# Keys of two chunks ahead of the values, one feature product per gap, and reciprocals spread by DMAs in SBUF, in a linear-attention layer on eight cores

## The chip, the cores and the metric

One Trainium2 chip, eight cores, all running the same program, each on one of the eight sequences of the batch (2048 tokens of 1024 numbers). The cores exchange nothing. The time of a run is the device time of the slowest core in microseconds (us); less is better.

## What is computed

```python
x = x + attn(layernorm(x))        # linear attention, 16 heads of 64, 64 random features
x = x + ffn(layernorm(x))         # 1024 -> 4096, relu, -> 1024

def attn(x):
    q, k, v = split_heads(x @ w_qkv.T)
    phi = lambda z: exp(z @ rf.T / 8 - norm(z))          # norm over the 64 numbers of a head
    kv  = sum over tokens of phi(k) v                    # 64 x 64 per head
    den = phi(q) . (sum over tokens of phi(k)) + 1e-6
    return concat_heads(phi(q) kv / den) @ w_out.T + b_out
```

`layernorm` subtracts the mean over the 1024 numbers of a token and divides by the root of the variance plus 1e-5; it has no weights. The sums over tokens need every key and value of the sequence before the first query can be finished.

## The kernel before

The layout is features on partitions and tokens along the row, and tokens are worked on in four chunks of 512. All products take bf16 and add up in float32. TensorE's program is one list written out by hand, in slots. A slot is a group of eight 512-column products that fills one PSUM bank (`keys`, `values`, `queries`, `out_proj`), and there are eight slots per chunk and kind. Small products of other stages stand in the gaps between slots. `keys_half` makes the same group in two halves of 256 tokens, so that it can start on half a chunk.

The order is k0, v0, k1, v1, k2, v2, k3, v3, then q0 to q3, then the output projections o0 to o3, and last the FFN (`ffn_up`, `ffn_down`). The big groups rotate over three PSUM banks (PA and half of PB). The other five banks serve features, statistics and norms: `RB`, four banks, and `B7`, one bank.

**First layer norm.** `stats1` sums the tokens and their squares (made by `x_squares`, line 890) with a matrix of ones. ScalarE squares and copies (`small_stats`, lines 662 to 670), VectorE subtracts (`variance`, 897), ScalarE takes Ln and Exp. `bcast` (220, 222) spreads mean and reciprocal deviation over 128 partitions, ScalarE copies them (`mean_rstd`, 679), and VectorE subtracts and multiplies (`normalise`, 907 and 910). Only then can the chunk's first key group start.

**Queries.** `query_features` (363) puts four feature products in a row into the four `RB` banks, and ScalarE takes the exponentials out of them into `q_p` (766). `denominators` (373) writes the sums for all heads to `B7`. VectorE adds (956) and takes reciprocals into `r_b` (964): 32 rows of use, two heads each, in partitions 0 to 3, 32 to 35, 64 to 67 and 96 to 99. `expand` (388) spreads each of these rows over the 64 partitions of its head by four products with a matrix of ones, again into `RB`, and VectorE multiplies `q_p` by it (`scale`, 973). A chunk takes two times four such products. `out_proj` then reads `q_p`, and VectorE adds bias and the old x into `x2` (`residual`, 980), which empties the bank.

**Second layer norm.** The same as the first, on `xb`, a bf16 copy of `x2` by ScalarE; its squares are one VectorE operation of 4096 elements a chunk (`ln2_squares`, 985), and `ln2_normalise` (993, 996) makes `u2`, which the FFN reads.

**Queues.** GpSimd (POOL) issues the loads that turn float32 into bf16, in this order: tokens of chunk 0, key weights in eight pieces, constants, value weights, tokens of chunk 1, and later the rest. SyncE (SP) loads the tokens again for the residual (1211), and stores the output (1230). Both queues run in order.

Of the kernel before, what the change touches and what calls it, by code (L numbers as in the profile page):

```python
# [19 lines left out]
NC = T // CT  # L20
# [7 lines left out]
    "dve_init", "act_init",  # L28
# [6 lines left out]
    "pe_ex", "dve_at",  # L35
    "pe_out", "dve_x2", "act_xb", "dve_lsq", "dve_lsub", "dve_u2",
# [4 lines left out]
    + tuple(f"d_xr{c}" for c in range(NC)) + ("d_w1a", "d_w1b", "d_w2a", "d_w2b")  # L41
# [3 lines left out]
N_INIT = 23  # L45
WARM = 28


def build_nc():
# [12 lines left out]
    csth = dram("csth", [128, 576])  # L62
# [3 lines left out]
    with ExitStack() as es:  # L66
# [34 lines left out]
        k_c = at("k_c", 4096, BF16, r_x2)  # L101
        kp_c = at("kp_c", 4096, BF16, r_x2 + 8192)
        v_c = at("v_c", 4096, BF16, r_x2 + 16384)
        kpre = [at(f"kpre{i}", 1024, F32, r_x2 + 24576 + 4096 * i) for i in range(2)]
        xin = [at(f"xin{i}", 4096, BF16, r_x2 + 32768 + 8192 * i) for i in range(2)]
        xsq = at("xsq", 4096, BF16, r_x2 + 49152)
        ksq = at("ksq", 4096, BF16, r_x2 + 57344)
# [4 lines left out]
        q_p = [at(f"q_p{i}", 4096, BF16, off) for i, off in enumerate((r_t, r_t + 8192, r_wo))]  # L112
# [7 lines left out]
        warm = at("warm", 512, BF16, r_t)  # L120
        cst = new("cst", 8, F32)
        bias = new("bias", 48, F32)
        cb = new("cst_bf", 576, BF16)
# [3 lines left out]
        zst = [new(f"zst{i}", 256, BF16) for i in range(3)]  # L127
# [8 lines left out]
        kvt = new("kvt", 1024, BF16)  # L136
        lq = new("lq", 512, F32)
        r_e = [new(f"rE{i}", 512, F32) for i in range(2)]
        r_d = new("rD", 512, F32)
        r_b = [new(f"rB{i}", 512, BF16) for i in range(2)]  # L140
        assert place["at"] <= base + size, place["at"] - base - size
# [4 lines left out]
        selx = cb[:, 320:576]  # L146
# [9 lines left out]
        B7 = BANK[7]  # L156
        UP = [PB, PA]
# [9 lines left out]
        SLOTS = [("k", 0), ("v", 0), ("k", 1), ("v", 1), ("k", 2), ("v", 2), ("k", 3), ("v", 3),  # L167
                 ("q", 0), ("q", 1), ("q", 2), ("q", 3), ("o", 0), ("o", 1), ("o", 2), ("o", 3)]
        EMPTIED = {"k": "act_k", "v": "act_v", "q": "act_q", "o": "dve_x2"}

        def slot_no(kind, c):
            return SLOTS.index((kind, c))

        def big_bank(kind, c, g):
            return BANK[(8 * slot_no(kind, c) + g) % 3]

        def big_before(kind, c, g):
            n = 8 * slot_no(kind, c) + g - 3
            if n < 0:
                return None  # L180
            k, cc = SLOTS[n // 8]
            return EMPTIED[k], 8 * cc + n % 8 + 1

        def at_count(c, p):
            return 8 * c + p + 1

        LN1 = [(0, 0, 1), (0, 1, 1), (1, 0, 1), (1, 1, 1), (2, 0, 2), (3, 0, 2)]
        UNIT = {(c, h): n for n, (c, h, w) in enumerate(LN1)}

        def mr_no(c, h):  # L190
            return 2 * c + h

        def pe_prog(t):
# [18 lines left out]
            def stats1(c, h, w):  # L212
                for hh in range(h, h + w):
                    t.wait_ge(S[f"d_x{c}{hh}"], 16)
                t.wait_ge(S["dve_xsq"], 2 * c + h + w)
                stats(xin[c % 2], xsq, [(hh, xin_view) for hh in range(h, h + w)])

            def bcast(unit, z, h):
                t.wait_ge(S["act_r"], unit + 1)
                t.matmul(B7[:, 0:HT], sel[:, 128 * h:128 * h + 128], zst[z][:], start=True, stop=True,  # L220
                         skip_group_check=True)
                t.matmul(B7[:, HT:512], sel[:, 256 + 128 * h:384 + 128 * h], zst[z][:], start=True,
                         stop=True, skip_group_check=True).then_inc(S["pe_bc"], 1)

# [4 lines left out]

            def keys_half(c, j, h):  # L230
                if c == 0 and h == 0:
                    t.wait_ge(S[f"d_wk{j}"], 16)
                if h == 0:
                    free("k", c, j)
                if j == 0:
                    t.wait_ge(S["dve_u"], 2 * (2 * c + h) + 1)
                for dc in range(8):
                    if j == 0 and dc == 4:
                        t.wait_ge(S["dve_u"], 2 * (2 * c + h) + 2)
# [6 lines left out]
            def keys(c, j):  # L246
                free("k", c, j)
                if j == 0:
                    t.wait_ge(S["dve_u"], 2 * (2 * c + 2))
# [5 lines left out]
            def values(c, g):  # L255
                r, s4 = divmod(g, 4)
                if c == 0 and s4 == 0:
                    t.wait_ge(S[f"d_wv{r}"], 16)
                free("v", c, g)
# [6 lines left out]
            def key_norms(c):  # L266
                if c == 0:
                    t.wait_ge(S["d_cst"], 16)
                t.wait_ge(S["dve_ksq"], 8 * c + 8)
                t.wait_ge(S["act_mr"], mr_no(c, 1) + 1 if c == 0 else 2 * min(c + 2, 4))  # L270
                if c > 0:
                    t.wait_ge(S["dve_ssb"], c)
                for s4 in range(4):
                    for p in range(8):
                        i = t.matmul(B7[:, s4 * 16:(s4 + 1) * 16],
                                     ksq[:, p * 512 + s4 * 128:p * 512 + (s4 + 1) * 128],
# [4 lines left out]
            def key_features(c, s4):  # L281
                t.wait_ge(S["act_k"], 8 * c + 8)
                if 4 * c + s4 > 0:
                    t.wait_ge(S["dve_kpre"], 4 * c + s4)
                for p in range(8):
                    i = t.matmul(PC[:, p * 128:(p + 1) * 128],  # L286
                                 k_c[:, p * 512 + s4 * 128:p * 512 + (s4 + 1) * 128], rf2,
# [1015 lines left out]
```

## Time and profile before

| | us |
|---|---|
| median of 3 runs | 787.88 (787.29 to 787.93) |
| the profiled execution | 790.77 |
| its span, slowest core (core 4) | 789.2 |
| spans of the other cores | 784.0 to 786.3 |
| TensorE busy in that span | 740.1 (94%) |
| VectorE, ScalarE busy | 255.7, 221.5 |

All times below are on core 4 and count from the start of its span, so they belong to the 789.2 us, not to the median. The stages follow from the first group of each kind: first key product at 20.96 us, first values at 41.06, queries from 180.3, output projections from 258.4, FFN from 338.98 to the end. In the timeline, a number in brackets is how long the engine sat idle just before, and who released it.

### The profile page before, as it was taken

The numbers are of one execution on the slowest core, as the hardware profiler recorded it, in microseconds if no ns is written. First come the engines' busy times: TensorE is split into PE (matmuls) and PEld (weight loads), VectorE is DVE, ScalarE is ACT, GpSimd is POOL, SyncE is SP. The second block draws the span as 40 slices with busy tenths as digits, with TensorE's granted clock in tenths as the row PEclk, the third lists the DMA queues.
The fourth block names the chain that finished last, engine by engine and source line by source line (L and its number), as shares of the span: only waits on it lengthen the run. The fifth ranks groups of instructions, "written<-read, shape, count | busy, mean of one in ns | idle before, by whom it ended". The sixth has DMA issues, their size and how long they took to land.

```text
span 789.2 us, 10503 instructions; the slowest of 8 cores (784.0 to 789.2 us)
## 1 busy us (share of the span) xinstructions
PE 740.1 (94%) x4104; PEld 355.5 (45%) x4178; DVE 255.7 (32%) x327; ACT 221.5 (28%) x330; POOL 21.0 (3%) x43
## 2 busy tenths in 40 slices
PE   5897898999997989789999999999999999999998
PEld 2655554555432334234444444444444444444443
DVE  3434525231424778644310301302203103103013
ACT  1353344444555542344022021031030130220210
POOL 4001000000000000000000000000000000000000
PEclk9998999999999999989999999999999999999999
DMA  8992910003460760000004060022240032603114
GB/s 122 163 153 34 157 26 2 1 1 86 129 107 1 127 193 2 0 1 1 1 1 93 14 107 0 2 53 54 36 71 1 1 57 50 106 29 141 46 54 160
DMA packets 16576, 46.99 MB, mean 60 GB/s; under 512 B 1168, under 2 KB 9488, under 8 KB 13712
## 3 DMA queue, kind: packets, MB, share of 16 engines
q0 software_dynamic: 5616, 29.51, 22.8%
q1 hardware_dynamic: 10912, 16.80, 6.2%
q8 instruction: 35, 0.57, 0.3%
q14 instruction: 13, 0.11, 0.0%
HBM read 67.43 MB, written 8.39 MB: 96 GB/s over the span
## 4 chain that ended last, share of the span: by engine, by line
PE 88%; DVE 6%; issue 3%; ACT 2%; DVEq 0%; ACTq 0%
PE PA L195 30%; PE PB L195 22%; PE PD L195 14%; PE PC L195 14%; DVE xin L907 1%; PE PA L491 1%; PE PD L201 1%; PE PC L286 1%; DVE u L910 1%; DVE q_p L973 1%; ACT q_p L766 1%; DVE xb L993 1%; DVE x L980 0%; PE PB L296 0%; DVE xsq L890 0%
## 5 line engine op out<-in xcount | busy, mean ns | idle before, releaser
L195 PE MATMUL PB<-u,w1g 128*128 128x512 bf16 x501 | 116.6, 383 | 6.9 <-DVE u L996 6.1
L195 PE MATMUL PA<-u,w1g 128*128 128x512 bf16 x500 | 115.0, 379 | 0.6
L195 PE MATMUL PD<-h_sb,w2g 128*128 128x512 bf16 x503 | 115.1, 379 | 0.5
L195 PE MATMUL PC<-h_sb,w2g 128*128 128x512 bf16 x501 | 115.0, 379 | 0.6
L857 ACT ACTIVATE h_sb<-PB,bias 128x1024 bf16<-128x1024 f32 x32 | 35.6, 1113 | 278.7 <-PE PB L195 278.7
L1137 DVE TENSOR_TENSOR x<-x,PC 128x1024 f32<-128x1024 f32 x24 | 29.3, 1222 | 193.0 <-PE PC L195 193.0
L195 PEld LDWEIGHTS PB<-u,w1g 128*128 128x128 bf16 x512 | 50.5, 99 | 67.7 <-issue 9.0
L195 PEld LDWEIGHTS PC<-h_sb,w2g 128*128 128x128 bf16 x512 | 50.0, 98 | 60.5
L195 PEld LDWEIGHTS PD<-h_sb,w2g 128*128 128x128 bf16 x512 | 50.0, 98 | 60.5
L195 PEld LDWEIGHTS PA<-u,w1g 128*128 128x128 bf16 x512 | 50.0, 98 | 59.9 <-issue 0.4
L857 ACT ACTIVATE h_sb<-PA,bias 128x1024 bf16<-128x1024 f32 x32 | 35.6, 1113 | 69.7 <-PE PA L195 69.7
L195 PE MATMUL PA<-u,wk_bf 128*128 128x256 bf16 (+1 forms) x260 | 44.9, 326 | 6.3 <-DVE u L910 6.0
L1137 DVE TENSOR_TENSOR x<-x,PD 128x1024 f32<-128x1024 f32 x24 | 29.3, 1222 | 52.9 <-PE PD L195 52.9
L195 PE MATMUL PA<-q_p,wf 128*128 128x512 bf16 x171 | 42.0, 389 | 4.0 <-DVE x L980 2.5
L195 PE MATMUL PA<-u,wq_bf 128*128 128x512 bf16 x165 | 38.7, 379 | 0.3 <-issue 0.2
L195 PE MATMUL PA<-wv_bf,u 128*128 128x512 bf16 x163 | 38.6, 379 | 0.3
L195 PEld LDWEIGHTS PA<-u,wk_bf 128*128 128x128 bf16 x264 | 26.6, 104 | 20.6 <-issue 8.0
L1145 DVE SCALAR_TENSOR_TENSOR ostg<-PC,bias,x 128x1024 f32<-128x1024 f32 x8 | 10.3, 1284 | 72.8 <-PE PC L195 72.8
L918 DVE TENSOR_TENSOR ksq<-k_c 128x512 bf16<-128x512 bf16 x32 | 13.6, 425 | 57.1 <-ACT k_c L686 57.1
L195 PEld LDWEIGHTS PA<-q_p,wf 128*128 128x128 bf16 x176 | 16.9, 100 | 25.2 <-issue 8.0
L925 DVE SCALAR_TENSOR_TENSOR kpre<-PC,cst,nke 128x1024 f32<-128x1024 f32 x16 | 20.5, 1284 | 19.4 <-PE PC L286 19.3
L195 PEld LDWEIGHTS PA<-u,wq_bf 128*128 128x128 bf16 x168 | 16.0, 98 | 19.5 <-issue 1.2
(124 smaller groups left out, 630.2 us busy)
## 6 DMA issues: line engine op xcount, KB each, us to landing
x<-xh SPq DMA_DIRECT2D x8, 1024.0 KB, 12.0
w1g<-w POOLq DMA_DIRECT2D x8, 1024.0 KB, 9.5
w2g<-w POOLq DMA_DIRECT2D x8, 1024.0 KB, 12.8
outT<-ostg SPq DMA_DIRECT2D x15, 512.0 KB, 2.7
xin<-xh POOLq DMA_DIRECT2D x8, 512.0 KB, 15.7
wk_bf<-wk POOLq DMA_DIRECT2D x8, 256.0 KB, 15.9
wv_bf<-wv POOLq DMA_DIRECT2D x2, 1024.0 KB, 28.9
wq_bf<-wq POOLq DMA_DIRECT2D x2, 1024.0 KB, 23.1
```

Source lines behind the costliest of these rows:

```text
L195: return t.matmul(out, lhsT, rhs, start=k == 0, stop=k == n - 1)
L201: i = t.matmul(B7[row + 32 * h:row + 32 * h + 32, 0:HT], ones[:], view(src, dc, h), start=dc == 0, stop=dc == 7, skip_group_check=True)
L286: i = t.matmul(PC[:, p * 128:(p + 1) * 128], k_c[:, p * 512 + s4 * 128:p * 512 + (s4 + 1) * 128], rf2, start=True, stop=True, skip_group_c ...
L491: t.matmul(BANK[0], warm[:, 0:128], warm[:], start=True, stop=True)
L766: s.activation(out=q_p[c % 3][:, p * 512:(p + 1) * 512], in_=RB[p % 4], func=AF.Exp, scale=cst[:, ONE8_COL:ONE8_COL + 1]).then_inc(S["act_ ...
L857: s.activation(out=h_sb[:, (n % 8) * 1024:(n % 8 + 1) * 1024], in_=UP[n % 2][:], func=AF.Relu, bias=b1s[:, g * 4 + n % 4:g * 4 + n % 4 + 1 ...
L907: v.tensor_sub(xq, xq, mr[n % 2][:, None, 0:HT].broadcast_to([128, 4, HT])).then_inc(S["dve_sub"], 1)
L910: v.tensor_mul(uq, xq, mr[n % 2][:, None, HT:512].broadcast_to([128, 4, HT])).then_inc(S["dve_u"], 1)
L918: v.tensor_mul(ksq[:, j * 512:(j + 1) * 512], a, a).then_inc(S["dve_ksq"], 1)
L925: v.scalar_tensor_tensor(out=kpre[s4 % 2].ap().rearrange("p (a f) -> p a f", a=16), in0=PC.ap().rearrange("p (a f) -> p a f", a=16), scala ...
L1137: v.tensor_add(xs, xs, pv).then_inc(S["dve_acc"], 1)
L1145: v.scalar_tensor_tensor(out=ostg[k % 4].ap().rearrange("p (c t) -> p c t", c=2), in0=pv, scalar=b2s[:, j:j + 1], in1=xs, op0=OP.add, op1= ...
```

## The change

Three things, in one rewrite of the attention's half of the program.

**Keys of two chunks first, from mean-free tokens.** The order becomes k0, k1, v0, v1, k2, v2, k3, v3. For chunks 0 and 1 the mean alone is taken first (`mean_sums`, `mean_out`), `centre` writes tokens minus mean to `u`, and the keys are made from these. The variance is summed from ScalarE's squares of the centred tokens (`centred_squares`, `var_sums`, `rstd_out`) while key groups run. The reciprocal deviation is multiplied into the keys as VectorE takes them out of PSUM (`keys` in VectorE's program) and into `u` later (`rescale`), before the values need it. Key squares of these chunks move to ScalarE. The first piece of the key weights comes in float32 by SP's queue and is turned to bf16 by ScalarE. The tokens of chunk 1 are loaded ahead of the value weights. The row of products that warms TensorE up falls from 28 to 13.

**One feature product in each gap.** `query_feature(c, p)` stands after each slot, in place of fours. The folding products move one chunk earlier. The squares of the second layer norm move from VectorE to ScalarE, in eight pieces, and `stats2` of chunks 0 to 2 now all stand among the projections.

**Reciprocals spread by DMAs.** `expand` is gone. SP issues 16 DMAs per chunk, each reading one 1 KB row of `r_b` and writing it to 64 partitions of a new tile `rbc`; `scale` reads `rbc` in SBUF instead of PSUM.

```diff
-            def expand(c, r):
-                t.wait_ge(S["dve_rec"], 2 * c + 2)
...
-                for g in range(4):
-                    t.matmul(RB[g], selx[32 * g:32 * g + 32, r * 128:(r + 1) * 128],
-                             r_b[c % 2][32 * g:32 * g + 32, :],
-                             start=True, stop=True).then_inc(S["pe_ex"], 1)
...
+            def spread(c):
+                q.wait_ge(S["dve_rec"], 2 * c + 2)
+                if c > 0:
+                    q.wait_ge(S["dve_at"], 8 * c)
+                for p in range(8):
+                    for hh in range(2):
+                        row = 32 * (p % 4) + 2 * (p // 4) + hh
+                        q.dma_start(out=rbc[64 * hh:64 * hh + 64, p * 512:(p + 1) * 512],
+                                    in_=r_b[c % 2][row:row + 1, None, :].broadcast_to([1, 64, 512])
+                                    ).then_inc(S["d_rb"], 16)
...
+            def scale(c, p):
+                if p == 0:
+                    v.wait_ge(S["d_rb"], 256 * (c + 1))
+                    v.wait_ge(S["pe_den"], c + 1)
+                qv = q_p[c][:, p * 512:(p + 1) * 512]
+                v.tensor_mul(qv, rbc[:, p * 512:(p + 1) * 512], qv).then_inc(S["dve_at"], 1)
...
+            def centre(c, h):
...
+                v.tensor_copy(zm[h][0:32, :], BU[h][0:32, 0:HT]).then_inc(S["dve_zm"], 1)
+                v.wait_ge(S["pe_bm"], n + 1)
...
+                v.tensor_copy(mt[h][:], BU[h][:, 0:HT]).then_inc(S["dve_mt"], 1)
...
+                for q in range(2):
+                    v.tensor_sub(uv[:, 4 * q:4 * q + 4, :], xv[:, 4 * q:4 * q + 4, :],
+                                 mt[h][:, None, :].broadcast_to([128, 4, HT])).then_inc(S["dve_cen"], 1)
+
+            def keys(c, j):
...
+                v.tensor_mul(k_c[c][:, j * 512:(j + 1) * 512], big_bank("k", c, j),
+                             rt[c][:]).then_inc(S["dve_k"], 1)
...
             def out_proj(c, j):
                 free("o", c, j)
-                if j == 0:
-                    t.wait_ge(S["dve_at"], 8 * c + 8)
                 for p in range(8):
+                    if j == 0:
+                        t.wait_ge(S["dve_at"], 8 * c + p + 1)
```

TensorE in the third query chunk's projections, before. PD is the bank B7, wq_bf the query weights, rB the reciprocals.

```order
L195 MATMUL PA<-u,wq_bf 128x512 [waits act_q]
L195 MATMUL PA<-u,wq_bf 128x512 x7
L388 MATMUL PB<-rB_102,cst_bf 128x512 [waits dve_rec,act_qt]
L388 MATMUL PC<-rB_102,cst_bf 128x512 x2
L388 MATMUL PD<-rB_102,cst_bf 128x512
L195 MATMUL PB<-u,wq_bf 128x512 [waits act_q]
```

The same engine and place now, around q3's third and fourth slot. L202 is what L195 was, L414 the single feature product, L427 the denominators.

```order
L202 MATMUL PB<-u,wq_bf 128x512 x7
L414 MATMUL PC<-q_c_67,cst_bf 128x512 [waits act_qt,act_q]
L427 MATMUL PD<-q_p_70,scols 32x512 [waits act_qt,act_ql]
L427 MATMUL PD<-q_p_70,scols 32x512 x7
L202 MATMUL PA<-u,wq_bf 128x512 [waits act_q]
L202 MATMUL PA<-u,wq_bf 128x512 x7
L414 MATMUL PD<-q_c_67,cst_bf 128x512 [waits act_qt,act_q]
```

No product waits for reciprocals any more, and each gap holds one feature product that waits for ScalarE's exponential of four products back.

VectorE during the first output projections (o0), before: the residual sums (L980), with `scale` of chunk 1 (L973) from the fourth on.

```order
L980 SCALAR_TENSOR_TENSOR x_43<-PA,bias,x_43 128x512 [waits pe_out]
L973 TENSOR_TENSOR q_p_64<-PB,q_p_64 128x512 [waits pe_ex,pe_den]
L973 TENSOR_TENSOR q_p_64<-PC,q_p_64 128x512 [waits pe_ex] x2
L973 TENSOR_TENSOR q_p_64<-PD,q_p_64 128x512 [waits pe_ex]
L980 SCALAR_TENSOR_TENSOR x_43<-PA,bias,x_43 128x512 [waits pe_out]
L956 TENSOR_TENSOR rD<-PD,rE_99 128x512 [waits pe_den,act_re,dve_rec]
```

The same engine and place now. L1084 is the residual sum, L1077 the scaling.

```order
L1084 SCALAR_TENSOR_TENSOR x_43<-PA,bias,x_43 128x512 [waits pe_out]
L1077 TENSOR_TENSOR q_p_70<-rbc,q_p_70 128x512 [waits d_rb,pe_den]
L1077 TENSOR_TENSOR q_p_70<-rbc,q_p_70 128x512
L1084 SCALAR_TENSOR_TENSOR x_43<-PA,bias,x_43 128x512 [waits pe_out]
L1077 TENSOR_TENSOR q_p_70<-rbc,q_p_70 128x512 x2
L1084 SCALAR_TENSOR_TENSOR x_43<-PB,bias,x_43 128x512 [waits pe_out]
```

The first scaling of a chunk now waits for all 16 DMAs of that chunk, and the last three residual sums of the chunk before stand behind it.

SyncE's queue now, from the residual loads to the stores; before, eight residual loads stood there and nothing else.

```order
L1320 DMA x_43<-xh 128x8x256 [waits pe_kv,pe_ks,pe_kf,act_kp]
L1320 DMA x_43<-xh 128x8x256 x3
L1330 DMA rbc<-rB_107 64x1x512 [waits pe_fold,dve_rec]
L1330 DMA rbc<-rB_107 64x1x512 x15
L1330 DMA rbc<-rB_108 64x1x512 [waits dve_rec,dve_at]
L1330 DMA rbc<-rB_108 64x1x512 x15
```

From the second chunk on, its 16 DMAs start when the scaling of the chunk before is done; the other four residual loads went to GpSimd's queue.

## Rows read from the trace of the kernel before

**Rows 1.** The page: TensorE's busy time and its 40 slices, with the granted clock.

```profile
PE 740.1 (94%) x4104; PEld 355.5 (45%) x4178; DVE 255.7 (32%) x327; ACT 221.5 (28%) x330; POOL 21.0 (3%) x43
...
PE   5897898999997989789999999999999999999998
...
PEclk9998999999999999989999999999999999999999
```

**Rows 2.** Busy time by stage: start:end, length, engines (instructions), clock, DMA share, GB/s.

```profile
0.00:180.30 180.30, 155.48 (x1251) 92.61 (x1268) 71.09 (x120) 70.90 (x121) 12.50 (x27) 0.96 0.47 72
180.30:258.40 78.10, 71.47 (x397) 31.58 (x404) 28.89 (x54) 39.38 (x71) 1.18 (x3) 0.98 0.35 81
258.40:339.00 80.60, 68.62 (x383) 28.50 (x389) 61.58 (x78) 30.49 (x56) 0.95 (x2) 0.96 0.34 79
339.00:789.20 450.20, 444.56 (x2077) 202.79 (x2120) 94.10 (x77) 80.78 (x84) 6.33 (x12) 1.00 0.20 47
```

**Rows 3.** TensorE's timeline: start, duration, operation, [idle before]; start and chunk 1.

```profile
5.78 9.01 PE L491 MATMUL PA<-warm 128*128 128x512 bf16 x28 [5.78 <-DVE nke L883]
...
20.96 0.60 PE L195 MATMUL PA<-u,wk_bf 128*128 128x256 bf16 x4 [0.37 <-DVE u L910]
...
41.06 1.67 PE L195 MATMUL PB<-wv_bf,u 128*128 128x512 bf16 x7
...
61.06 0.27 PE L220 MATMUL PD<-zst,sel 128*128 128x256 bf16 x1 [1.46 <-ACT zst L670]
...
70.67 0.60 PE L195 MATMUL PA<-u,wk_bf 128*128 128x256 bf16 x4 [1.66 <-DVE u L910]
```

**Rows 4.** The same, in the values, the queries, the projections and at the FFN's start.

```profile
141.53 0.61 PE L286 MATMUL PC<-cst_bf,k_c 128*128 128x128 bf16 x8
141.97 3.62 PE L195 MATMUL PA<-wv_bf,u 128*128 128x512 bf16 x16
145.43 1.89 PE L195 MATMUL PB<-wv_bf,u 128*128 128x512 bf16 x8
...
246.40 0.37 PE L388 MATMUL PB<-rB,cst_bf 32*128 32x512 bf16 x1 [1.99 <-ACT q_p L766]
...
321.52 3.03 PE L195 MATMUL PA<-q_p,wf 128*128 128x512 bf16 x8 [2.52 <-DVE x L980]
...
324.87 2.22 PE L195 MATMUL PA<-q_p,wf 128*128 128x512 bf16 x8
...
338.98 1.01 PE L195 MATMUL PB<-u,w1g 128*128 128x512 bf16 x2 [6.14 <-DVE u L996]
```

**Rows 5.** Groups of instructions on VectorE: count, busy us, mean ns, idle before.

```profile
L980 DVE SCALAR_TENSOR_TENSOR x<-PA,bias,x 128x512 f32<-128x512 f32 x22 | 16.1, 734 | 12.9 <-PE PA L195 12.7
L964 DVE RECIPROCAL rB<-rD 128x256 bf16<-128x256 f32 x8 | 13.9, 1742 | 0.6 <-DVE rD L956 0.3
...
L943 DVE TENSOR_TENSOR qsq<-q_c 128x512 bf16<-128x512 bf16 x32 | 12.7, 417 | 36.3 <-ACT q_c L728 32.5 <-PE PD L347 3.8
...
L907 DVE TENSOR_TENSOR xin<-xin,mr 128x1024 bf16<-128x1024 bf16 x16 | 11.0, 686 | 8.6 <-ACT mr L679 8.6
...
L897 DVE TENSOR_TENSOR vt<-PD,msq 64x256 f32<-64x256 f32 (+1 forms) x10 | 4.3, 427 | 21.5 <-ACT msq L662 21.4
```

**Rows 6.** Landing times of GpSimd's first token load (issued at 1.56) and chunk 1's last two (8.44, 8.95).

```profile
xin<-xh POOLq DMA_DIRECT2D x1, 512.0 KB, 7.1
...
xin<-xh POOLq DMA_DIRECT2D x2, 512.0 KB, 35.8
```

**Rows 7.** SyncE's timeline: the issue of the first residual load, 1 MB.

```profile
188.39 0.62 SPq L1211 DMA_DIRECT2D x<-xh  x1
```

**Rows 8.** Its 512 KB stores from 128 partitions: issue durations in ns, min, median, max.

```profile
L1230 SPq DMA_DIRECT2D outT<-ostg x15: 332/333/348, 708.2 to 784.1; - x15
```

**Rows 9.** DMA of 190 to 192 us, in 40 slices: the residual load of rows 7 starts.

```profile
GB/s 0 0 0 0 0 0 0 0 0 0 0 0 0 0 0 0 102 0 82 102 184 102 61 41 61 61 41 82 102 123 143 225 225 287 369 369 328 348 369 389
DMA packets 205, 0.21 MB, mean 105 GB/s; under 512 B 0, under 2 KB 205, under 8 KB 205
```

More of the change, by code:

```diff
@@ L126, in build_nc @@
         sel = new("sel", 512, BF16)
-        zst = [new(f"zst{i}", 256, BF16) for i in range(3)]
+        zst = new("zst", 256, BF16)
         msq = new("msq", 256, F32)
@@ L136, in build_nc @@
         kvt = new("kvt", 1024, BF16)
+        o_q = place["at"]
         lq = new("lq", 512, F32)
@@ new lines, in pe_prog @@
+            mean_out(1, 0)
+            keys_half(1, 0, 0)
+            mean_sums(1, 1)
+            keys_half(1, 1, 0)
+            mean_out(1, 1)
+            keys_half(1, 2, 0)
+            var_sums(1, 0)
+            keys_half(1, 3, 0)
+            keys_half(1, 0, 1)
+            rstd_out(1, 0)
+            keys_half(1, 1, 1)
+            var_sums(1, 1)
+            keys_half(1, 2, 1)
+            keys_half(1, 3, 1)
+            rstd_out(1, 1)
+            for j in range(4, 8):
+                keys(1, j)
@@ new lines, in pe_prog @@
+            for j in range(8):
+                keys(2, j)
+                if j == 0:
+                    keys_values(1, 0)
+                    keys_values(1, 1)
+                elif j == 1:
+                    key_sums(0)
+                elif j == 2:
+                    keys_values(1, 2)
+                    keys_values(1, 3)
+                elif j == 3:
+                    key_sums(1)
+                elif j == 4:
+                    t.wait_ge(S["dve_ssb"], 2)
+                    stats1(3)
@@ new lines, in act_prog @@
+            for c in (1, 2, 3):
+                for j in range(8):
+                    queries(c, j)
+                    if c == 1 and j == 0:
+                        fold_out(15)
+                    query_exp(c - 1, j)
+                    if j == 0:
+                        query_norms(c - 1)
+            for j in range(8):
+                query_exp(3, j)
+                if j == 0:
+                    query_norms(3)
+                if j > 0:
+                    x2_bf16(0, j - 1)
+            x2_bf16(0, 7)
@@ new lines, in dve_prog @@
+            for j in range(8):
+                residual(2, j)
+                if j == 0:
+                    ln2_normalise(0, 0)
+                elif j == 2:
+                    variance(3)
+                elif j == 1:
+                    ln2_normalise(0, 1)
+                elif j >= 4:
+                    scale(3, 2 * j - 8)
+                    scale(3, 2 * j - 7)
+            for j in range(8):
+                residual(3, j)
+                if j == 0:
+                    ln2_normalise(1, 0)
+                elif j == 2:
+                    variance(4)
+                elif j == 1:
+                    ln2_normalise(1, 1)
```

936 lines of the change are left out of this document (477 added, 459 removed).

## The prediction

> **What bounds the kernel now.** I read the page's slices first: TensorE is busy 94% of the span, and its digits are all 9 in the second half [rows 1]. What can be won lies in the first half. The table by stage sizes it [rows 2]. In 180.3 us of keys and values TensorE is idle 24.8, in the 78.1 of queries 6.6, in the 80.6 of projections 12.0, in 450.2 us of FFN 5.6. The clock is below full (0.96 to 0.98) in the first three. The timeline names the waits: 5.8 us for the first memsets, spins until the first tokens are in, 20.96 us until the first key product, a chain through ScalarE and VectorE for each half of chunk 1 [rows 3], about 2 us for an expansion whose banks the exponentials hold, and 6.1 us for the second layer norm's `u` ahead of the FFN [rows 4]. VectorE is behind in the projections: 61.6 busy of 80.6 [rows 2]. So the change attacks the right places. The question is what its DMAs bring in place of the expansions.
>
> **Start and keys (0 to 180.3).** The memsets lose two of 0.27 us each. 13 cold spins: the 28 took 9.0 us [rows 3], and at 0.427 us for 13 to 14 cold ones and 0.213 for the rest that fits, so 13 take 5.5 and end near 10.8, behind the tokens' landing at 8.7 [rows 6]. The new chain to the first key group is a mean sum (0.9), two small VectorE copies (0.43 each, as `variance` [rows 5]), one product (0.3), one subtraction (0.69 [rows 5]) and some 0.15 per hand-over: first key product near 14.1, 6.9 earlier than 20.96. From there TensorE's own work to the end of v3 is counted by slot: two slots take 3.46 from start to start and a feature group 0.44 [rows 4]. 64 slots of 1.73 make 110.7; 16 feature groups and 12 key-value groups of the same size (eight products of 128 columns) 12.5; norms and key sums, seven of 32 tiny products, 6.2 at 0.9 each; the statistics, now mean and variance one after the other, about 10.7. Together 140. New waits, walked through: 1.7 in each of chunk 0 and chunk 1 while mean and squares are made, 1.7 at the second half of chunk 1, 1.1 where the keys of chunk 1 wait for VectorE's multiplications, and small ones, 7 in all. For a spell at half clock after them I add 3, for which the trace has the like at the same place (a slice at 8 in [rows 1]). 14.1 + 150 gives 164 to 165 in place of 180.3: **15.3 gained**, 12 to 18. Its cover: chunk 1's tokens must have landed by 33.7. They land at 44 to 46 now [rows 6], behind 4 MB of value weights; ahead of these, at the same rate of 2 MB in 6 us, they land at 32. If they slip by 2 us, 2 us are lost.
>
> **Queries and projections.** The same count: q0 to q3 is 32 slots (55.4), 16 folds (3.4), the last key-value products and sums (2.7), 24 single features (5.2), norms and denominators (3.0), together 69.7 for 78.1: **8.4 gained**. o0 to o3 is 55.4, features, norms and denominators 3.5, three statistics with their spreading 4.1, and 0.5 at each of four chunk borders, where the first group waits for the last scalings: 65.0 for 80.6, so **15.6 gained**, of which 6.1 is the wait ahead of the FFN, which goes since the squares are on ScalarE and chunks 0 and 1 are normalised in o2 and o3. VectorE there does eight residual sums, eight scalings and one normalisation in a chunk, some 13 of 16 us, and keeps up. One statistic less in the FFN gives 1.4. All this adds up to 15.3 + 8.4 + 15.6 + 1.4 = **40.7**, if the reciprocals are always there in time.
>
> **The DMAs.** No row shows a DMA within SBUF, nor one that draws many packets out of one partition, so S, the time from a chunk's first issue to its last landing, is bounded from both sides. From below by the issues: 16 of at least 0.33 us [rows 8] and the 2.4 us that the first residual load took from its issue (188.39) to its first packets [rows 7, 9], 7.7 us. The packets themselves, 1024 of 1 KB, would then be hidden: the residual loads move as many, and reach 389 GB/s [rows 9], 2.7 us for 1 MB. From above by packets one after another. 389 GB/s over 16 engines is 24.3 GB/s for one, or 0.042 us for a packet; 1024 of them are 43.1 us, with the 2.4 in front 45.5. The residual loads reach their rate by going to 128 partitions, 16 engines each to its own; here all 64 packets of a DMA come out of one partition, and a queue is served in order, so sixteen engines side by side are just what the nearest row cannot vouch for. I take S = 41, near the upper end, a little overlap between successive DMAs taken off.
>
> Here the Trainium skill speaks, against this change. The residual row reaches 389 GB/s [rows 9], which would make S small. "SBUF — State Buffer", section "Door 1: The DMA port swizzle (why `[64,N]` ≈ `[32,N]`)", says that a DMA's rate goes by how many of 16 ports its partitions reach, some 27 GB/s each, and puts partitions 0 to 3 and 32 to 35 on one port, 64 to 67 and 96 to 99 on another. By it, an estimate: 1 MB takes 38.5 us through one port at a time and 19.3 through both at once. No row here shows a port.
>
> **What S costs.** A chunk of projections is 16.2 us. Its DMAs start when the scaling of the chunk before is done, and the next chunk's first group can end only 5.5 us after they land: eight scalings at the pace of 0.36 us of the squares [rows 5], three residual sums at 0.66 queued between them behind the wait, and hand-overs. So each of o1, o2 and o3 is late by S + 5.5 - 16.2, or S - 10.7. For o0 the DMAs start in q2, with two reciprocals of 1.7 us ahead of them [rows 5], and the slack is 19. At S = 41: 22 + 3 x 30.3 = 113. After each such wait TensorE runs at the lower clock for a while: after 2.5 us of idle a slot took 3.0 and the one after it 2.2 in place of 1.7 [rows 4], 2 us for each of four, 8. Together 121. Covered by nothing: TensorE has no other work that does not need `q_p` scaled.
>
> Sum: 789.2 - 40.7 + 121 = 869.5 of span. The profiled execution has 1.6 more than its span and is 2.9 above the median, so on the median's scale the forecast is 787.9 - 40.7 + 121 = **868.2 us**, 10% slower.
>
> **Rivals.** *The reads run side by side* (S from 8 to 12). For it: the packets are as large as those of the residual loads, which run at 389 GB/s [rows 9], and all 16 engines take part. Against: the single source. No stall then; 787.9 - 40.7 is 747, with S = 12 751. *Half side by side* (S from 20 to 30), if DMAs from different partitions overlap although one partition's packets do not: at S = 24 the stalls are 5 + 3 x 13.3 + 6 for the clock = 51, time 798. This is where the sign turns: at S = 21 the stalls are 2 + 31 + 6 = 39 and the time is that of before. *By the ports* (38.5 or 19.3 with 2.4 in front): as a mechanism, packets from one group of eight partitions share one engine's worth of rate. With S = 41 it gives the forecast's 868, with 21.7 it gives 790. The page is that of the sentence above. *The gains elsewhere are smaller*: every idle of the start is walked through, and VectorE is close in o2; 10 us lost there shifts all cases, 757 instead of 747.
>
> **Chances.** S of 31 to 46: 0.47, time 828 to 887. S of 20 to 31: 0.16, 785 to 828, of it 0.02 faster and 0.03 the same. S below 20: 0.35, 744 to 780. Other (0.02), slower. So faster by over 0.2% 0.37, within 0.2% 0.03, slower 0.60; 0.2% is what a measurement of this kernel can tell. Both signs hold much, so the range for 8 in 10 takes in both: 745 to 884. The likeliest case's own range is 828 to 884.
>
> **What the profile would show.** First key product near 14, values from 57 (with k1 in front of them), first query slot near 165, q2 and q3 without a wait above 1 us. The issue-to-landing times of the 16 DMAs and the distance from the first issue to VectorE's first scaling of the chunk give S directly. If the forecast holds, TensorE has four idles of 20 to 30 us ahead of the first group of o0 to o3, VectorE waits at its first scaling of each chunk for a DMA, and DMA bandwidth in these stretches is about 25 GB/s. If S is under 10, these idles are absent and the FFN starts near 299 rather than 338.98. An idle that grows ahead of the FFN, or landings of chunk 1's tokens after 34, would say that the 40.7 was too much.

## The result, and the profile after it

The changed kernel takes 844.97 us (median of 4 runs, 843.29 to 845.97), the kernel before, run beside it, 787.90 (787.29 to 788.36). The ratio is 1.0723, with a 95% interval of 1.0703 to 1.0742: the change makes the kernel 7.2% slower. The forecast was 868.2, in a range of 745 to 884. Every time below is of runs in which both halves of the chip ran at the same clock; one experiment had no such run and is read on the six cores whose clock was not lowered, and where fewer than three runs were left, their number is said.

The page of the kernel after. TensorE's slices [rows 1 is the same of before], the granted clock, and the shares of the chain that ended last:

```profile
PE 742.7 (88%) x4050; PEld 345.3 (41%) x4050; DVE 237.4 (28%) x317; ACT 244.9 (29%) x359; POOL 24.0 (3%) x46
...
PE   6889999999936081628999999999999999999998
...
PEclk9999999999968585959999999999999999999999
...
PE 75%; SPq 12%; DMA 5%; DVE 4%; ACT 2%; issue 2%; DVEq 0%; ACTq 0%
...
rbc<-rB SPq DMA_DIRECT2D x64, 64.0 KB, 8.3
```

The holes of the start have gone from the slices, and four new ones stand in the projections, with the clock down in each. SyncE's queue and the DMAs, which the chain had no need of before, now hold 17% of it.

TensorE's timeline of the kernel after: first key product, first value product, first query group, then the first group of each projection chunk o0 to o3 and the group in front of o3's, and the FFN's first product.

```profile
14.27 1.20 PE L202 MATMUL PC<-u,wk_bf 128*128 128x256 bf16 x8 [1.47 <-DVE u L968]
...
59.68 1.89 PE L202 MATMUL PA<-wv_bf,u 128*128 128x512 bf16 x8
...
165.43 1.89 PE L202 MATMUL PA<-u,wq_bf 128*128 128x512 bf16 x8
...
248.11 4.03 PE L202 MATMUL PB<-q_p,wf 128*128 128x512 bf16 x8 [12.68 <-DVE q_p L1077]
...
296.17 2.72 PE L202 MATMUL PA<-q_p,wf 128*128 128x512 bf16 x6 [28.48 <-DVE x L1084]
...
334.85 2.72 PE L202 MATMUL PA<-q_p,wf 128*128 128x512 bf16 x6 [19.32 <-DVE x L1084]
...
350.84 3.62 PE L202 MATMUL PA<-q_p,wf 128*128 128x512 bf16 x16
...
373.59 2.72 PE L202 MATMUL PB<-q_p,wf 128*128 128x512 bf16 x6 [19.14 <-DVE x L1084]
...
393.22 3.62 PE L202 MATMUL PB<-u,w1g 128*128 128x512 bf16 x16
```

The first key product is at 14.3 (20.96 before [rows 3]) and the queries start at 165.4 (180.3 [rows 2]). The waits ahead of o0 to o3 are 12.7, 28.5, 19.3 and 19.1, together 79.6 us. The granted clock is 0.50 (1.2 GHz) from 248.1 to 252.2, the first group of o0, 0.89 in the 3.8 us after it and 1.00 (2.4 GHz) from 256 on. For the waits the profile names VectorE, so its timeline says what it had waited for: the first scaling of each chunk.

```profile
247.54 0.76 DVE L1077 TENSOR_TENSOR q_p<-rbc,q_p 128x512 bf16<-128x512 bf16 x2 [16.81 <-DMA rbc<-rB]
...
294.50 0.76 DVE L1077 TENSOR_TENSOR q_p<-rbc,q_p 128x512 bf16<-128x512 bf16 x2 [30.95 <-DMA rbc<-rB]
...
333.17 0.76 DVE L1077 TENSOR_TENSOR q_p<-rbc,q_p 128x512 bf16<-128x512 bf16 x2 [22.24 <-DMA rbc<-rB]
...
337.17 0.75 DVE L1077 TENSOR_TENSOR q_p<-rbc,q_p 128x512 bf16<-128x512 bf16 x2
...
371.91 0.76 DVE L1077 TENSOR_TENSOR q_p<-rbc,q_p 128x512 bf16<-128x512 bf16 x2 [23.13 <-DMA rbc<-rB]
```

The issues on SyncE's queue, a window for each chunk: issue durations (ns, min, median, max), first and last start; for the second chunk, the times to landing too.

```profile
L1330 SPq DMA_DIRECT2D rbc<-rB x16: 539/1994/2484, 213.7 to 239.0; - x16
...
L1330 SPq DMA_DIRECT2D rbc<-rB x16: 463/690/4125, 251.4 to 277.0; - x16
DMA to landing us min/median/max: 4.5/10.8/17.3
...
L1330 SPq DMA_DIRECT2D rbc<-rB x16: 463/2002/2492, 299.3 to 324.6; - x16
...
L1330 SPq DMA_DIRECT2D rbc<-rB x16: 463/1666/3116, 338.0 to 363.3; - x16
```

S, from the first issue to VectorE's first scaling, is 33.9 for o0 (213.7 to 247.5), 43.2 for o1, 33.9 for o2 and 33.9 for o3. An issue takes 0.46 us at the least and 2.0 in the median of o0's and o2's. The DMA rate in 40 slices of 300 to 338 us, a stretch in which no other load or store runs:

```profile
DMA  3978878886778878647787977788879682000000
GB/s 23 31 25 27 29 25 28 27 28 52 73 29 28 30 25 37 44 39 59 25 29 24 31 26 30 64 41 28 27 25 31 23 29 23 8 0 9 0 0 0
```

The engines are busy 70 to 80% of the time and move 25 to 31 GB/s between them. The three short rises to 59, 64 and 73 are where the row order passes between partitions 0 to 3 or 32 to 35 and partitions 64 to 67 or 96 to 99. The passage from partitions 0 to 3 to 32 to 35, and from 64 to 67 to 96 to 99, shows no such rise. That is the lead which the experiments follow.

### The profile page after: what moved, and what is told of

The parts are those of the page before. It is cut to its first block, busy times and chain, and to the rows that moved or that the text cites. A ratio compares the mean times of both kernels' runs of the same rounds, so it can differ in the third digit from the quotient of the medians.

```text
span 844.4 us, 10390 instructions; the slowest of 8 cores (839.2 to 844.4 us)
## 1 busy us (share of the span) xinstructions
PE 742.7 (88%) x4050; PEld 345.3 (41%) x4050; DVE 237.4 (28%) x317; ACT 244.9 (29%) x359; POOL 24.0 (3%) x46
## 4 chain that ended last, share of the span: by engine, by line
PE 75%; SPq 12%; DMA 5%; DVE 4%; ACT 2%; issue 2%; DVEq 0%; ACTq 0%
PE PA L202 24%; PE PB L202 18%; PE PC L202 14%; PE PD L202 13%; SPq L1330 12%; DMA rbc<-rB 5%; DVE q_p L1077 1%; PE PC L337 1%; DVE x L1084 1%; PE PD L519 1%; ACT xsq L686 1%; PE PD L237 0%; ACT u L829 0%; PE PD L208 0%; DVE u L968 0%
## 5 line engine op out<-in xcount | busy, mean ns | idle before, releaser
L202 PE MATMUL PA<-u,w1g 128*128 128x512 bf16 x512 | 116.9, 382 | 0.0
L202 PE MATMUL PB<-u,w1g 128*128 128x512 bf16 x512 | 115.7, 379 | 0.0
L202 PE MATMUL PD<-h_sb,w2g 128*128 128x512 bf16 x512 | 115.7, 379 | 0.0
L202 PE MATMUL PC<-h_sb,w2g 128*128 128x512 bf16 x512 | 115.7, 379 | 0.0
L202 PE MATMUL PA<-q_p,wf 128*128 128x512 bf16 x168 | 43.5, 408 | 48.1 <-DVE x L1084 47.8
L202 PEld LDWEIGHTS PA<-u,w1g 128*128 128x128 bf16 x512 | 50.2, 98 | 61.3 <-issue 2.0
L202 PEld LDWEIGHTS PC<-h_sb,w2g 128*128 128x128 bf16 x512 | 50.2, 98 | 60.3
L202 PEld LDWEIGHTS PD<-h_sb,w2g 128*128 128x128 bf16 x512 | 50.2, 98 | 60.3
L202 PEld LDWEIGHTS PB<-u,w1g 128*128 128x128 bf16 x512 | 50.0, 98 | 60.3
L202 PE MATMUL PB<-q_p,wf 128*128 128x512 bf16 x88 | 25.3, 428 | 32.0 <-DVE x L1084 19.1
L202 PEld LDWEIGHTS PA<-q_p,wf 128*128 128x128 bf16 x168 | 16.7, 101 | 72.3 <-issue 56.7
L824 ACT CAST xb<-x 128x512 bf16<-128x512 f32 x32 | 19.2, 615 | 88.7 <-DVE x L1084 82.2
L202 PE MATMUL PA<-u,wq_bf 128*128 128x512 bf16 x176 | 41.6, 379 | 0.0
L202 PE MATMUL PA<-wv_bf,u 128*128 128x512 bf16 x176 | 41.1, 379 | 0.0
L1077 DVE TENSOR_TENSOR q_p<-rbc,q_p 128x512 bf16<-128x512 bf16 x32 | 12.0, 416 | 93.1 <-DMA rbc<-rB 93.1
L202 PE MATMUL PA<-u,wk_bf 128*128 128x512 bf16 (+1 forms) x160 | 33.6, 358 | 0.8 <-DVE k_c L975 0.8
L202 PEld LDWEIGHTS PB<-q_p,wf 128*128 128x128 bf16 x88 | 8.7, 101 | 46.1 <-issue 39.4
## 6 DMA issues: line engine op xcount, KB each, us to landing
w2g<-w POOLq DMA_DIRECT2D x8, 1024.0 KB, 15.3
```

What stands on the lines that cost most here:

```text
L202: return t.matmul(out, lhsT, rhs, start=k == 0, stop=k == n - 1)
L824: s.copy(out=xb[c % 2][:, j * 512:(j + 1) * 512], in_=x2[:, c * 4096 + j * 512:c * 4096 + (j + 1) * 512]).then_inc(S["act_xb"], 1)
L1077: v.tensor_mul(qv, rbc[:, p * 512:(p + 1) * 512], qv).then_inc(S["dve_at"], 1)
```

## The experiments

**Theory:** SBUF has an outlet for each group of eight partitions ({0 to 3, 32 to 35}, {64 to 67, 96 to 99}, and so on), and all 16 source rows of a chunk lie behind two of them. **Rivals:** a cost of each small DMA on its queue; a limit of a single partition; the receiving 64 partitions. In the kernel a row of reciprocals stands alike in eight partitions of its quadrant (32g + 4m + r, m from 0 to 7), so the source can be moved without changing a result. The ratio of each run is to the kernel before, run beside it, which took 787.9 to 791.1 us there; a difference of 2 or 3 us between two experiments is therefore read from the ratios and the traces.

**Without the spreading.** The first run sizes the rest of the change.

```diff
+            v.memset(rbc[:], 1.0)          # once, after the folds
-                    v.wait_ge(S["d_rb"], 256 * (c + 1))
+                    v.wait_ge(S["dve_rec"], 2 * c + 2)
-            for c in range(NC):
-                spread(c)
```

> Left out: the 64 spreading DMAs; rbc is filled once with ones by VectorE, and the first scaling of a chunk waits for the reciprocals instead of the DMAs. What is left is the rest of the change. Forecast: 747, if the gains elsewhere are the 40.7 of the sum. By the idles seen in the changed kernel: 845 less 79.6 of idle ahead of o0 to o3 and less 4 to 8 for the clock behind them, 757 to 761. If something else is in the way (VectorE in the projections, landings), over 765, with idles ahead of o1 to o3 or the FFN.

Measured: 758.2 us, ratio to before 0.9594 (0.9570 to 0.9618). Busy time by stage, columns as in [rows 2]:

```profile
0.00:165.60 165.60, 153.41 (x1170) 81.91 (x1171) 70.03 (x114) 76.00 (x118) 11.95 (x26) 0.99 0.48 79
165.60:235.40 69.80, 69.80 (x401) 31.66 (x400) 31.24 (x54) 43.06 (x76) 0.00 (x0) 1.00 0.20 61
235.40:305.40 70.00, 65.17 (x398) 28.97 (x396) 49.81 (x75) 47.00 (x86) 5.16 (x7) 1.00 0.45 106
305.40:756.50 451.10, 445.27 (x2085) 202.00 (x2083) 90.20 (x75) 78.87 (x80) 6.87 (x13) 1.00 0.22 50
```

So the spreading costs 844.4 - 756.5 = 87.9 us of span: 79.6 of idle, and 9.0 more busy time of TensorE (742.7 in place of 733.7) for the same products, less 0.7 that the run without the spreading idles more elsewhere. The time is within the 757 to 761 worked out from the idles; it is 11 above the 747 of the prediction, so the gains elsewhere were smaller.

**The source rows, one partition for each DMA.**

```diff
-                        row = 32 * (p % 4) + 2 * (p // 4) + hh
+                        row = 32 * (p % 4) + 4 * ((2 * p + hh) % 8) + 2 * (p // 4) + hh
```

> Each DMA of the spreading still draws 64 packets out of one partition, but the 16 DMAs of a chunk take it in turn from eight groups of four partitions (the reciprocals of a head stand alike in eight partitions of a quadrant, so the result is the same). In the changed kernel the first eight come from partitions 0 to 3, 32 to 35, 64 to 67, 96 to 99 only. The idles ahead of the first groups there (12.7 at S 33.8; 28.5 at S 43.2; 19.2 at 33.9) give stall = (S - 21) for o0 and (S - 14.7) for o1 to o3. Theory, a group of neighbouring partitions has one outlet of 25 to 31 GB/s and DMAs from other groups run beside it: with some 4 DMAs in flight (issue to landing 8.3 us, one every 2.1) S falls to 9 to 18, no stall above 3, time 755 to 765. Rival, each partition or each small DMA has its own cost, or the 64 receiving partitions set the rate: S stays at 34, time 843 to 847. Rival, the queue serves one DMA at a time: also 34.

Measured: 774.4 us, ratio 0.9802 (0.9775 to 0.9828). One line of index arithmetic takes 70 us off. S is 16.6 for o3 (285.2 to 301.8), with no other load beside it:

```profile
L1330 SPq DMA_DIRECT2D rbc<-rB x16: 464/626/1197, 285.2 to 297.4; - x16
DMA to landing us min/median/max: 3.6/3.9/4.5
...
301.77 0.76 DVE L1077 TENSOR_TENSOR q_p<-rbc,q_p 128x512 bf16<-128x512 bf16 x2 [5.61 <-DMA rbc<-rB]
```

The changed kernel's successive DMAs come out of different partitions already, so a limit of the single partition, a cost of a DMA or one of the receiving side can't tell the two kernels apart; the group does. (The rows in partitions 0 and 1 of a quadrant are read first and those in 2 and 3 later; no run sets these against each other, so that all four share an outlet is not shown.) The time is 10 above what I expected since S stayed at 16.6 to 20.6 in o1 to o3, above the 14.7 that the projections hide.

**The same partitions in another order.**

```diff
-                for p in range(8):
-                    for hh in range(2):
+                for a in range(2):
+                    for g, hh in ((0, 0), (2, 0), (0, 1), (2, 1), (1, 0), (3, 0), (1, 1), (3, 1)):
+                        p = 4 * a + g
```

> The changed kernel with its 16 DMAs of a chunk in another order: by turns from quadrants 0 and 2, then from 1 and 3; the same source partitions (0 to 3, 32 to 35, 64 to 67, 96 to 99), the same packets, the same result. In the changed kernel 0 and 1 stand side by side and then 2 and 3, and the DMA rate rises only where it passes from 1 to 2. Theory: {0 to 3, 32 to 35} have one outlet of about 31 GB/s and {64 to 67, 96 to 99} another. Two outlets in use at once: S = 1 MB / 62 GB/s + 3 = 18 to 22, with the loads beside it in o1 to 27; stalls 0 + 8 to 12 + 2 x 3 to 7, time 773 to 787. Rival, each quadrant of partitions or each single partition has its outlet and a queue is served in order: S stays at 34, 843 to 847. Rival, all these partitions share one: the same.

Measured: 795.6 us, ratio 1.0076 (1.0050 to 1.0101), and S of 22 for o0 and o3 (300.6 to 322.6), 28.0 for o1, 23.4 for o2:

```profile
L1331 SPq DMA_DIRECT2D rbc<-rB x16: 464/620/1987, 300.6 to 317.2; - x16
...
322.59 0.76 DVE L1077 TENSOR_TENSOR q_p<-rbc,q_p 128x512 bf16<-128x512 bf16 x2 [11.19 <-DMA rbc<-rB]
```

The order alone takes S from 34 to 22. An outlet for each quadrant would have let quadrants 0 and 1 overlap in the first order as 0 and 2 do in this one; a pairing of 0 with 1 and 2 with 3 gives both. The time is outside what I gave, 773 to 787: I had hoped for twice 31 GB/s, and o1 was 28, not below 27. Without the 2.4 us to the first packets [rows 7, 9], 1.05 MB in 19.6 us is 53 GB/s, about twice 27.

**Fewer packets, as many DMAs.**

```diff
-rbc[64 * hh:64 * hh + 64, ...],  in_=r_b[...].broadcast_to([1, 64, 512])
+rbc[64 * hh:64 * hh + 16, ...],  in_=r_b[...].broadcast_to([1, 16, 512])
```

> Each of the 16 DMAs of a chunk goes to 16 partitions instead of 64: the same number of DMAs from the same source partitions, a quarter of the packets. Left out: three quarters of rbc hold ones, not reciprocals. Theory, packets out of a group of source partitions set S: S = 33.9 / 4 plus the latency, 9 to 12, no stall, time as without the spreading (747 to 761). Rival, a fixed cost of a small DMA on its queue (2.1 each): S stays at 34, time 843 to 847.

Measured: 763.4 to 769.0 us of span on the six cores, 2 to 8 above what I gave, since o2 still waits 8.2 us beside the loads, and S 11.9 for o3. The landings of o3's DMAs on core 5; on core 1, one of the six, they and S are the same:

```profile
L1332 SPq DMA_DIRECT2D rbc<-rB x16: 502/574/744, 283.7 to 293.3; - x16
DMA to landing us min/median/max: 2.0/2.1/2.2
```

A DMA of 16 packets lands in 2.1 us, one of 64 from an outlet to itself in 3.9: 48 KB more in 1.8 us, 27 GB/s. A fixed cost of 2 us for each DMA in the queue would have kept S at 34, and falls.

**Eight source partitions in each DMA.**

```diff
-                                    in_=r_b[c % 2][row:row + 1, None, :].broadcast_to([1, 64, 512])
+                                    in_=r_b[c % 2][row:row + 29:4, None, :].broadcast_to([8, 8, 512])
```

> Each DMA reads its row from eight partitions, 4 apart, that hold the same values, eight packets from each, in place of 64 from one. Same DMAs, same packets, same result. Theory of the group's outlet: eight outlets within one DMA, S down to the issues, 8 to 12, no stall, time 747 to 761, and under the run in which only the order of the sources changes, if DMAs are served one behind the other. Rival of the receiving side or of the cost of a packet within SBUF: S 34, time 843 to 847.

Measured: 774.3 us in one run (span 772.7), above the 747 to 761 that I gave and no faster than with one source. The DMA itself did what the theory says. In 40 slices of 278 to 290 us of this kernel the last DMAs for o2 run alone at 190 GB/s:

```profile
GB/s 188 191 184 195 184 191 191 191 191 184 154 99 51 7 0 0 0 0 0 27 0 0 0 0 0 0 0 0 0 0 0 0 0 0 0 119 99 82 137 55
```

For o3 S is 12.4 (287.3 to 299.7), sixteen issues of 0.61 and the landing:

```profile
L1330 SPq DMA_DIRECT2D rbc<-rB x16: 607/607/627, 287.3 to 297.5; - x16
```

For o1 and o2 it is 17.9 and 22.3, where loads of GpSimd run beside. That may be a second cause, and the next runs are on it.

**GpSimd's loads out of the way**, in the changed kernel and in the one with eight sources.

```diff
             g.wait_ge(S["pe_qf"], 32)
+            g.wait_ge(S["d_rb"], 512)
             load_residual(3)
+            g.wait_ge(S["d_rb"], 768)
             load_w2(0)
             load_w2(1)
```

> The changed kernel with the spreading as it is, but GpSimd's queue issues the last residual loads only when the spreading for o1 has landed, and the two w2 loads when that for o2 has. Theory: the 8 MB of loads beside the spreading for o1 made its S 43.2 in place of 33.9; it falls to 34, its idle from 28.5 to 19, time 834 to 838, with nothing new late. Rival: S of o1 is longer for another reason, 843 to 847; or the loads move the loss on into o2 or to the start of the FFN, same time.

> Both: each spreading DMA reads from eight partitions 4 apart that hold the same row, and GpSimd's loads wait for the spreadings. With eight sources S was 12.4 for o3, where no load ran beside it, and 17.9 and 22.3 for o1 and o2, where loads did. Theory: S 12 to 14 for all, below the 14.7 that the projections leave; no stall, time as without the spreading, 757 to 761. Rival: S of o1 and o2 stays at 18 or more (something else than the loads), 766 to 775.

Measured: 835.9 us for the first, ratio 1.0576 (1.0557 to 1.0596), as expected; o1's idle falls from 28.5 to 20.6 and its S from 43.2 to 35.3, with the first 2 MB of the residual loads still beside it:

```profile
288.55 2.72 PE L202 MATMUL PA<-q_p,wf 128*128 128x512 bf16 x6 [20.57 <-DVE x L1084]
```

So some 9 of the 87.9 us were contention with the loads. The second takes 767.7, ratio 0.9711 (0.9690 to 0.9732), against 757 to 761 expected; it lies in the range of its rival, with S of 16.7 for o1 and 15.4 for o3. Its o1 still waits, behind `load_residual(2)`, which I had not moved, and o3 behind the two moved w2 loads:

```profile
255.85 1.02 PE L202 MATMUL PA<-q_p,wf 128*128 128x512 bf16 x4 [2.81 <-DVE x L1084]
...
295.46 1.02 PE L202 MATMUL PB<-q_p,wf 128*128 128x512 bf16 x4 [0.81 <-DVE x L1084]
```

**By way of device memory.**

```diff
+                for g in range(4):
+                    q.dma_start(out=scr[c].rearrange("h (a g) f -> g a h f", a=2)[g],
+                                in_=r_b[c % 2][32 * g:32 * g + 4, :]).then_inc(S["d_rs"], 16)
...
+                        q.dma_start(out=rbc[64 * hh:64 * hh + 64, q4 * 2048:(q4 + 1) * 2048],
+                                    in_=scr[c, hh, 4 * q4:4 * q4 + 4, :].rearrange("p f -> (p f)")[None, :].broadcast_to([64, 2048])
```

> The reciprocals go by way of device memory: four stores of 4 rows each (32 KB in all), and when they have landed four loads that read each row 64 times out of memory into 64 partitions, with GpSimd's loads apart as in the run beside it; same result. Theory: no SBUF partition is read more than once, S = four issues of 0.6 and about 2 to the landing, then the loads' issues and 2 to 5: 9 to 12, no stall, 757 to 761. Rival: two latencies and small rows make S 16 to 25, 762 to 790. Rival, the receiving side limits: S at 34.

Measured: 767.0 us, ratio 0.9701 (0.9681 to 0.9721), in the range of the first rival and not 757 to 761. For o0 it takes at most 11.5 us, from the first store at 213.3 to the last landing. Beside the w2 loads the four DMAs for o3 take 15 us to land, and TensorE waits 3.4 ahead of o2 and 2.9 ahead of o3:

```profile
L1336 SPq DMA_DIRECT2D rbc<-scr x4: 495/630/643, 275.8 to 277.7; - x4
DMA to landing us min/median/max: 12.8/15.2/15.7
```

It mends the outlet and is as exposed to the loads as the version inside SBUF.

**A semaphore for each pair of heads**, with eight sources (loads as in the changed kernel), with loads apart too (`load_residual(2)` among them), and with one source.

```diff
-                if p == 0:
-                    v.wait_ge(S["d_rb"], 256 * (c + 1))
+                v.wait_ge(S[f"d_rb{p}"], 32 * (c + 1))
...
-                if c > 0:
-                    q.wait_ge(S["dve_at"], 8 * c)
                 for p in range(8):
+                    if c > 0:
+                        q.wait_ge(S["dve_at"], 8 * (c - 1) + p + 1)
```

> Eight source partitions for each DMA, GpSimd's loads where the changed kernel has them, and in place of one wait for all 16 DMAs a semaphore for each pair of heads: VectorE scales a pair when its two DMAs have landed, SyncE overwrites a pair's part of rbc when that pair is scaled. Theory: the slack grows from 14.7 by about 4 (the next spreading starts with the first scaling of the chunk before, not the last) and the first scaling waits for 2 DMAs, not 16. With S of 12.4 to 22.3 as in the run with eight sources, only o2 could be late, by 0 to 4: 758 to 763. Rival: the loads of GpSimd beside it set the landings in any case, 768 to 775; or more semaphore waits on VectorE and SyncE cost as much as they bring, same as 767.

> As the run beside it, and GpSimd issues the residual loads for chunk 2 when the spreading for o1 has landed, and those for chunk 3 and the two w2 loads when that for o2 has. Theory: nothing in the spreading's way for o1 and o2, 757 to 760; o3's spreading meets the loads and has slack for it. Rival: a load now comes too late for its residual sum or the FFN, over 763, with an idle ahead of the FFN.

> The changed kernel with one source partition for a DMA as it is, and only the semaphores by pair. Theory: a chunk's DMAs still take 34, and a projection chunk takes 17.5 at its fastest, so the DMAs set the pace: 34 to 36 for each chunk in place of 38.7 (S, 3.8 of scalings and hand-over): o0 as before, o1 to o3 about 4 earlier each, 828 to 836. Rival: the scalings by pair hide most of S, under 800.

Measured: 766.4 us (0.9700, 0.9676 to 0.9724), 760.7 (0.9629, 0.9608 to 0.9651), and 805.2 and 807.0 in two runs. The first lies between its theory (758 to 763) and its rival (768 to 775): o2 alone still waits, 7.0 us for a pair whose landing the loads hold up.

```profile
277.89 0.58 PE L202 MATMUL PA<-q_p,wf 128*128 128x512 bf16 x1 [6.99 <-DVE q_p L1075]
```

The second is the **fastest version, 3.7% below before and 10% below the changed kernel**, 2.5 us from the run without any spreading and 0.7 above the 757 to 760 that I gave. TensorE still waits three times for a scaling, 1.4 us in all. The third missed my 828 to 836, and its rival's 800 too. Its 64 DMAs run from 213.4 to the last pair's scaling at 335.7, 122 us for four chunks or 30.6 each, and no longer 33.9 plus the hand-over: the queue is hardly ever empty, and its DMAs pass between the two outlets once more for each chunk. No run separates these two.

**The spins.** The fastest version with the number of spins of before.

```diff
-WARM = 13
+WARM = 28
```

> The fastest version so far (eight sources, semaphores by pair, loads apart; 760.7) with the 28 spins of the kernel before in place of 13. It tests the term of the start: the 13 end at 10.8 and the mean sums follow at once, so they are on the path. Theory: 15 more of 0.213 us put the mean sums at 14.1 and the first key product at 17.6 in place of 14.3, and all later by 3.2: 763.5 to 764.5. Rival, the start waits for tokens or for the value weights' landings further on and takes the delay up: the first value product where it was, near 59.7, time 760 to 761.5.

Measured: 763.25 us (760.7 with 13), with the first key product at 17.40 and the first query group at 168.60 (165.60 with 13). The queries start 3.0 us later, so nothing in the keys takes the delay up; the time is 2.5 longer. By the ratios (0.9650, 0.9628 to 0.9672, against 0.9629, 0.9608 to 0.9651) the end alone would not show it, the starts do.

```profile
5.22 8.77 PE L519 MATMUL PD<-warm 128*128 128x512 bf16 x28 [5.22 <-DVE nke L952]
...
17.40 1.20 PE L202 MATMUL PC<-u,wk_bf 128*128 128x256 bf16 x8 [1.48 <-DVE u L968]
...
168.60 1.89 PE L202 MATMUL PA<-u,wq_bf 128*128 128x512 bf16 x8
```

## Why the forecast came out as it did

The sign held, with a chance of 0.60 given to it and a range that took in both signs, and so did the path: DMAs that land later than the projections can hide, four idles of TensorE, and a lower clock behind each. Why the DMAs are slow was the rival's mechanism and not the forecast's, so that S came as near as 41 to 33.9 is in part luck. Sizes were off in both directions and partly cancel. Of the 23.2 us between 868.2 and 845.0 the stalls and the clock make 121 - 87.9 = 33.1 too much, the gains 40.7 - 32.7 = 8.0 too much the other way, and 1.9 is that the profiled run lies 2.9 above the median before and 1.0 above it after.

- **Start and keys, 15.3 forecast, 14.7 measured** (180.3 to 165.6). First key product 14.3 for 14.1, values from 59.7 for 57. The run with 28 spins shows that the shorter warm-up is 3 of it; no run separates the rest, the order of keys and values, the mean taken first and the loads.
- **Queries, 8.4 forecast, 8.3 measured.** No wait of TensorE is left there: 69.80 busy of 69.80.
- **Projections, 15.6 forecast, 10.6 measured.** The failed term is "0.5 at each of four chunk borders", 2 us for all waits. Without the spreading TensorE waits 4.8 there, and not at the borders but in the second layer norm's statistics, for ScalarE. The waits of that kernel from 235 to 306 us, and from 305 to the end:

```profile
PE PD L230 <- ACT zst L722: 3.6, 3, 1.5
PE PD L208 <- ACT u L829: 1.0, 2, 0.5
PE PB L202 <- DVE q_p L1076: 0.2, 1, 0.2
...
PE PD L208 <- ACT u L829: 2.5, 1, 2.5
```

  With the squares on ScalarE, VectorE is busy 49.8 of 70.0 us in place of 61.6 of 80.6 [rows 2], ScalarE 47.0 in place of 30.5. The 6.1 ahead of the FFN [rows 4] are gone, and ScalarE is late in their place: eight squares in a row take 4.27 us, and in o2 and o3 copies that wait 2.9 for VectorE's normalising stand ahead of its statistics. The other 2.2 are in TensorE's own count.
- **FFN, 1.4 gain forecast, 0.9 loss measured** (450.2 to 451.1). The last row above is the cause: the remaining statistic waits 2.5 for ScalarE's squares, and the products behind it are slower (16 in 4.26 us, not 3.62), as those behind the wait of 6.1 were before. I had counted an operation less and no wait for the one that stays.
- **S, 41 forecast, 33.9 three times and 43.2 once: 19.1 us too much over the four chunks, the largest miss.** The step that failed is the cause given for S. The forecast took "packets one after another" at one engine's share of 389 GB/s, 24.3 GB/s, which was near the measured 25 to 31. But it is not the queue or the partition that serves one at a time, as the run with other source rows shows (S 16.6 with DMAs of 64 packets from one partition each), but the group. The rival "by the ports" had the mechanism. By the Trainium skill, "SBUF — State Buffer", section "Door 1: The DMA port swizzle (why `[64,N]` ≈ `[32,N]`)", partitions 0 to 3 and 32 to 35 share a port, as do 64 to 67 and 96 to 99, at some 27 GB/s each. The traces agree with the pairing (S 22 with the two by turns, 34 without) and with the rate (25 to 31; 27 from the difference of 16 and 64 packets). Two by turns took 22.0, and the prediction's estimate by the page, 19.3 with 2.4 in front, is 21.7. One after the other took 33.9, less than its 38.5 with 2.4 in front; the rate rises at each of the three passages, where both are in use for a moment. The 43.2 was in no term: I had not placed the loads of GpSimd. While o1's spreading runs, six of them read 8 MB of float32, and between 248 and 300 us they write 6.29 MB:

```profile
q0 software_dynamic: 1376, 6.29, 47.5%
```

- **What S costs, S - 19 and S - 10.7 forecast, S - 21.2 and S - 14.7 measured as idle** (33.9 - 12.7; 43.2 - 28.5, 33.9 - 19.3, 33.9 - 19.1). This is 14.2 us of the miss, 2.2 in o0 and 4 in each of the others. The 5.5 us from the landing to the end of the next chunk's first group were right; in o3 the group ends at 377.5, 5.6 after the first scaling at 371.9:

```profile
376.46 1.01 PE L202 MATMUL PB<-q_p,wf 128*128 128x512 bf16 x2 [0.16 <-DVE q_p L1077]
```

  The 16.2 was too small. A chunk is 17.5 (70.0 / 4), and from the last scaling's end at 337.9 to the last group's end at 354.5 are 16.5, to which the next chunk's first group would add 1.7 if nothing held it, 18.2 in all. And the 5.5 held something that was counted again as clock. Each product needs only its own pair's scaling, so TensorE starts 1.7 after the landing (333.17 to 334.85) and works slowly through the rest of the 5.5; that part is busy time and not idle. With the measured S, the forecast's slack would have given 14.9 + 23.2 + 32.5 + 23.2 = 93.8 of stalls; they are 79.6.
- **The clock, 8 forecast, 9.0 measured as longer busy time.** After 12.7 us of idle eight products take 4.03 in place of 1.89 us, at a granted clock of 0.50. In o0 VectorE scales a pair every 0.5 us meanwhile, so a part of the 9.0 may be the pace of the scalings; no run separates it.
- **Where the sign turns.** Forecast at S = 21, 787.9. Alternating outlets gave S of 22 to 28 and 795.6 (0.8% slower), one outlet after another S of 16.6 to 20.6 and 774.4 (2.0% faster). "Half side by side", 798 at S = 24, came out near the former by two errors against each other: the gains were 8.0 smaller, and TensorE waits 30.8 us ahead of the four first groups there where the forecast has 45.

## What to carry to other kernels

How long a DMA that reads few partitions takes depends on which partitions they are: before a row is spread, ask whether its copies lie behind several outlets, and let each DMA read from all of them. Give each slice of a buffer that several DMAs fill its own semaphore, so that the first consumer waits for one landing and the next fill starts behind the first reader. And list which bulk loads are in flight in the stretch where a small latency-bound transfer is put; they were worth 9 us here, and decided the last 6 of the fastest version.

## What the runs showed of the hardware

- 16 DMAs of 64 KB out of partitions {0 to 3, 32 to 35} and {64 to 67, 96 to 99} run at 31 GB/s (1.05 MB in 33.9 us), though the 16 DMA engines are busy 65.0% of the 38 us that hold them. The same packets from eight groups, one for each DMA, take 16.6 us; from eight within each DMA 12.4, of which 9.7 are issues, and reach 190 GB/s in a stretch.
- An issue of SyncE took 0.46 us at the least, 2.0 in the median behind DMAs that land 8.3 us after their issue, and up to 4.1 beside the loads: a slow DMA holds up the engine that issues the next one too. Reading from eight partitions made the plain issue longer, 0.61.
- A spreading of 1 MB that takes 33.9 us alone takes 43.2 beside 8 MB of loads into all 128 partitions and 35.3 beside 2 MB of them; one of 12.4 takes 17.9 to 22.3. Whether they meet in the DMA engines or at the partitions is open.
